# Six input buffers, a layernorm root on GpSimd, and a respread first stage

## What was changed

Six buffers for input tiles in place of three, three of them in memory that attention uses later. Mean and variance stay in six places; the root and its reciprocal become an addition of epsilon and a power with the exponent -0.5 on GpSimd, in both layernorms, where GpSimd then subtracts the mean and multiplies. The bias for the queries is scaled on VectorE before the fifth tile, not before the first, and ScalarE waits for the constants only ahead of the first key projection. `START` is changed, and the queries wait for one tile less.

```diff
@@ -135,10 +135,10 @@
 
 
 
-START = (0, 1, 2, ("v", 0), 3, 4, ("v", 1), ("k", 0, 0), 5, ("k", 1, 0), 6, ("v", 2), 7, 8,
-         ("v", 3), ("k", 0, 1), 9, ("k", 1, 1), 10, ("q", 0, 0), ("q", 1, 0), 11, ("v", 4), 12,
-         ("v", 5), ("k", 0, 2), 13, ("k", 1, 2), 14, ("v", 6), 15, ("v", 7), ("k", 0, 3),
-         ("k", 1, 3), ("q", 0, 1), ("q", 1, 1))
+START = (0, 1, ("v", 0), 2, 3, ("v", 1), ("k", 0, 0), 4, ("k", 1, 0), 5, ("v", 2), 6, 7, ("v", 3),
+         ("k", 0, 1), 8, ("k", 1, 1), 9, ("q", 0, 0), 10, ("q", 1, 0), 11, ("v", 4), 12, ("v", 5),
+         ("k", 0, 2), 13, ("k", 1, 2), 14, ("v", 6), 15, ("v", 7), ("k", 0, 3), ("k", 1, 3),
+         ("q", 0, 1), ("q", 1, 1))
 
 UNITS = tuple([("k", a, s) for a in range(2) for s in range(4)] + [("v", v) for v in range(8)]
               + [("q", a, t) for a in range(2) for t in range(2)])
@@ -146,6 +146,7 @@
 FILL = (3, 3, 4, 4, 5, 6, 7, 8)
 N_ITEM = HEADS * QT
 W7 = 7 * 16
+N_XT = 6
 
 
 class Plan:
@@ -315,7 +316,7 @@
     PB = [at(f"PB{i}", [128, 2048], BF16, B0 + 160 + 4 * i) for i in range(2)]
     PTT = [at(f"PTT{i}", [128, 16 * 256], BF16, B0 + 168 + 8 * i) for i in range(2)]
 
-    XT = [at(f"XT{i}", [128, 2048], F32, B0 + 128 + 8 * i) for i in range(3)]
+    XT = [at(f"XT{i}", [128, 2048], F32, B0 + o) for i, o in enumerate((128, 136, 144, 160, 168, 176))]
     XTM = [at(f"XTM{i}", [128, 2048], BF16, B0 + 152 + 4 * i) for i in range(2)]
     WKX = at("WKX", [128, NCH * 256], BF16, B0 + 184)
 
@@ -349,13 +350,18 @@
     GP = SC[:, 0:1024]
     UP = SC[:, 1024:2048]
 
-    EPSC = STAT[:, 63:64]
     MASK = CST[:, C_MASK:C_MASK + 256]
     pl = Plan()
 
+    def mv(k):
+        return STAT[:, 8 + 2 * (k % N_XT):10 + 2 * (k % N_XT)]
+
+    def rstd(k):
+        return STAT[:, 24 + k % 2:25 + k % 2]
+
     S_ = nc.alloc_semaphore
     d_id, d_cst, d_bo, d_ds = S_("d_id"), S_("d_cst"), S_("d_bo"), S_("d_ds")
-    d_x = [S_(f"d_x{i}") for i in range(3)]
+    d_x = [S_(f"d_x{i}") for i in range(N_XT)]
     d_w = {t: S_(f"d_w{t}") for t in "qkv"}
     d_wobf = S_("d_wobf")
     d_xl, d_xs = S_("d_xl"), S_("d_xs")
@@ -367,12 +373,12 @@
     d_out = S_("d_out")
     t_tp, t_pj, t_qk, t_av, t_wo = S_("t_tp"), S_("t_pj"), S_("t_qk"), S_("t_av"), S_("t_wo")
     t_gate, t_up, t_dn = S_("t_gate"), S_("t_up"), S_("t_dn")
-    v_eps, v_qb, v_bn, v_ag, v_ln = S_("v_eps"), S_("v_qb"), S_("v_bn"), S_("v_ag"), S_("v_ln")
+    v_qb, v_bn, v_ln = S_("v_qb"), S_("v_bn"), S_("v_ln")
     v_msk, v_mx, v_ri, v_pn, v_tp = S_("v_msk"), S_("v_mx"), S_("v_ri"), S_("v_pn"), S_("v_tp")
     v_wo, v_dd, v_h, v_ys = S_("v_wo"), S_("v_dd"), S_("v_h"), S_("v_ys")
-    s_sd, s_tp, s_pj, s_ex, s_os = S_("s_sd"), S_("s_tp"), S_("s_pj"), S_("s_ex"), S_("s_os")
+    s_tp, s_pj, s_ex, s_os = S_("s_tp"), S_("s_pj"), S_("s_ex"), S_("s_os")
     s_gd, s_ud, s_sg = S_("s_gd"), S_("s_ud"), S_("s_sg")
-    p_nm, p_bo = S_("p_nm"), S_("p_bo")
+    p_mh, p_ve, p_rt, p_nm, p_bo = S_("p_mh"), S_("p_ve"), S_("p_rt"), S_("p_nm"), S_("p_bo")
 
     N_PJ = len(UNITS)
     LN_X = NCH
@@ -398,10 +404,10 @@
 
     def sync_prog(e):
         for k in range(NCH):
-            if k >= 3:
-                e.wait_ge(p_nm, k - 2)
-            e.dma_start(out=XT[k % 3][:, :], in_=x_hbm[k * 128:(k + 1) * 128, :]
-                        ).then_inc(d_x[k % 3], 16)
+            if k >= N_XT:
+                e.wait_ge(p_nm, k - N_XT + 1)
+            e.dma_start(out=XT[k % N_XT][:, :], in_=x_hbm[k * 128:(k + 1) * 128, :]
+                        ).then_inc(d_x[k % N_XT], 16)
 
         e.wait_ge(t_pj, last_pj(0, "k"))
         e.dma_start(out=BOBC[:, :], in_=fpc("bo_row", 2048).partition_broadcast(128)
@@ -464,16 +470,24 @@
             e.dma_start(out=dst[:, :], in_=row2d(fpc(f"w{t}{p}", WBLK), 128)
                         ).then_inc(d_w[t], 16)
 
+        def root(k, n):
+            e.tensor_scalar_add(STAT[:, 28:29], mv(k)[:, 1:2], EPS).then_inc(p_ve, 1)
+            e.wait_ge(p_ve, n)
+            e.tensor_tensor(rstd(k), STAT[:, 28:29], STAT[:, 29:30], ALU.pow).then_inc(p_rt, 1)
+            e.wait_ge(p_rt, n)
+
+        e.memset(STAT[:, 29:30], -0.5).then_inc(p_mh, 1)
         weights("v", 0, WV)
         weights("k", 0, WKX)
         weights("q", 0, WQ)
+        e.wait_ge(p_mh, 1)
         for k in range(NCH):
             e.wait_ge(v_ln, k + 1)
+            root(k, k + 1)
             if k >= 2:
                 e.wait_ge(t_tp, pl.n_tp[("x", k - 2, 1)])
-            e.tensor_scalar(XTM[k % 2][:, :], XT[k % 3][:, :], STAT[:, 47 + k % 3:48 + k % 3],
-                            STAT[:, 53 + k % 3:54 + k % 3], op0=ALU.add, op1=ALU.mult
-                            ).then_inc(p_nm, 1)
+            e.tensor_scalar(XTM[k % 2][:, :], XT[k % N_XT][:, :], mv(k)[:, 0:1], rstd(k),
+                            op0=ALU.subtract, op1=ALU.mult).then_inc(p_nm, 1)
         for p in range(1, PAIRS):
             if p > 1:
                 e.wait_ge(t_pj, last_pj(p - 1, "k"))
@@ -498,13 +512,13 @@
                 i.then_inc(p_bo, 1)
         for j in range(QT):
             e.wait_ge(v_ln, LN_X + j + 1)
+            root(j, LN_X + j + 1)
             if j >= 2:
                 e.wait_ge(t_tp, pl.n_tp[("y", j - 2, 1)])
             for q in range(4):
                 i = e.tensor_scalar(YTM[j % 2][:, q * 512:(q + 1) * 512],
                                     YSL[j % 3][:, q * 512:(q + 1) * 512],
-                                    STAT[:, 47 + j % 3:48 + j % 3],
-                                    STAT[:, 53 + j % 3:54 + j % 3], op0=ALU.add, op1=ALU.mult)
+                                    mv(j)[:, 0:1], rstd(j), op0=ALU.subtract, op1=ALU.mult)
             i.then_inc(p_nm, 1)
         e.wait_ge(t_wo, 32)
         for j in range(6):
@@ -516,10 +530,6 @@
         e.wait_ge(d_yr, 96)
 
     def vector_prog(e):
-        e.memset(EPSC, EPS).then_inc(v_eps, 1)
-        e.wait_ge(d_cst, 16)
-        e.tensor_scalar_mul(QB[:, :], CST[:, C_BQ:C_BQ + 16], RS128).then_inc(v_qb, 1)
-
 
         def bn(k, q, src):
             i = e.bn_stats(BST[k % 3][:, 6 * q:6 * q + 6], src)
@@ -529,16 +539,15 @@
         def ln_finish(k, n):
             m = k % 3
             e.wait_ge(v_bn, n)
-            e.bn_aggr(MV[m], BST[m][:, 0:24]).then_inc(v_ag, 1)
-            e.wait_ge(v_ag, n)
-            e.tensor_scalar_mul(STAT[:, 47 + m:48 + m], MV[m][:, 0:1], -1.0)
-            e.wait_ge(s_sd, n)
-            e.reciprocal(STAT[:, 53 + m:54 + m], STAT[:, 50 + m:51 + m]).then_inc(v_ln, 1)
+            e.bn_aggr(mv(k), BST[m][:, 0:24]).then_inc(v_ln, 1)
 
         for k in range(NCH):
-            e.wait_ge(d_x[k % 3], 16 * (k // 3 + 1))
+            if k == 4:
+                e.wait_ge(d_cst, 16)
+                e.tensor_scalar_mul(QB[:, :], CST[:, C_BQ:C_BQ + 16], RS128).then_inc(v_qb, 1)
+            e.wait_ge(d_x[k % N_XT], 16 * (k // N_XT + 1))
             for q in range(4):
-                bn(k, q, XT[k % 3][:, q * 512:(q + 1) * 512])
+                bn(k, q, XT[k % N_XT][:, q * 512:(q + 1) * 512])
             ln_finish(k, k + 1)
 
         def wo_evac(w):
@@ -628,12 +637,6 @@
         e.dma_start(out=CST[:, :], in_=row2d(fpc("const", 128 * C_ALL), 128)
                     ).then_inc(d_cst, 16)
 
-        def std(k, n):
-            m = k % 3
-            e.wait_ge(v_ag, n)
-            e.activation(STAT[:, 50 + m:51 + m], MV[m][:, 1:2], AF.Sqrt, bias=EPSC
-                         ).then_inc(s_sd, 1)
-
         def pj_evac(p, u):
             e.wait_ge(t_pj, pl.n_pj[(p, u)])
             src = GEN[pl.gen_bank[("pj", p, u)]][:, :]
@@ -672,23 +675,20 @@
                        TP[(pl.n_tp[key] - 1) % 2][:, :].rearrange("p (c n) -> p c n", n=128)
                        ).then_inc(s_tp, 1)
 
-        e.wait_ge(v_eps, 1)
-        std(0, 1)
-        e.wait_ge(v_qb, 1)
         for u in START:
             if isinstance(u, int):
-                if u + 1 < NCH:
-                    std(u + 1, u + 2)
                 x_evac(u)
             else:
+                if u == ("k", 0, 0):
+                    e.wait_ge(d_cst, 16)
+                elif u == ("q", 0, 0):
+                    e.wait_ge(v_qb, 1)
                 pj_evac(0, u)
 
         def wo_side(w):
             j, d = divmod(w, 4)
             if d == 1 and j:
                 y_evac(j - 1)
-            if d == 3:
-                std(j, LN_X + j + 1)
 
         for n in range(N_ITEM + 1):
             if n < N_ITEM:
@@ -748,7 +748,7 @@
                 wait_gen_free(e, key)
                 if p == 0:
                     need = {"v": lambda: 2 * u[1] + 1, "k": lambda: 4 * u[2] + 3,
-                            "q": lambda: 8 * u[2] + 7}[u[0]]()
+                            "q": lambda: 8 * u[2] + 6}[u[0]]()
                     e.wait_ge(s_tp, pl.n_evac[("x", need, 1)])
             if u[0] == "v":
                 k = 2 * u[1] + q // 2
@@ -904,8 +904,6 @@
                 i.then_inc(t_dn, 1)
 
     BST = [at(f"BST{i}", [128, 24], F32, B0 + 204 + 0.09375 * i) for i in range(3)]
```

(2 more changed lines are left out.)

## The program it belongs to

```python
def _layernorm(x, axis=-1, eps=1e-5):
    m = jnp.mean(x, axis=axis, keepdims=True)
    v = jnp.var(x, axis=axis, keepdims=True)
    return (x - m) / jnp.sqrt(v + eps)
...
    x = x + _L0_attn_ref(_layernorm(x, axis=-1), L0_attn_Wqkv, L0_attn_bqkv, L0_attn_Wo, L0_attn_bo)
    x = x + _L0_ffn_ref(_layernorm(x, axis=-1), L0_ffn_gate_w, L0_ffn_gate_scale, L0_ffn_up_w, L0_ffn_up_scale, L0_ffn_down_w, L0_ffn_down_scale)
```

## The kernel as it stood

| | before |
|---|---|
| time, median of 3 runs | 2317.52 us (2317.2 to 2498.5) |
| time of the profiled execution | 2317.09 us |
| its span (slowest core; all: 2310.7 to 2315.5) | 2315.5 us |
| TensorE matmuls busy | 2232.5 us, 96% |
| VectorE, ScalarE, GpSimd busy | 916.1, 670.5, 118.7 us |
| TensorE on the chain that ended last | 93% |

### Profiler output for the unedited kernel

How to read it: one execution, slowest core, us unless ns; L and a number is a source line. 1 busy time by engine, 2 the same in 40 slices (tenths; PEclk the granted TensorE clock), 3 DMA queues, 4 the chain that set the end, 5 groups by cost and what they waited for, 6 DMA issues and landing times.

```text
span 2315.5 us, 32249 instructions; the slowest of 8 cores (2310.7 to 2315.5 us)
## 1 busy us (share of the span) xinstructions
PE 2232.5 (96%) x12736; PEld 1180.2 (51%) x12736; DVE 916.1 (40%) x1290; ACT 670.5 (29%) x758; POOL 118.7 (5%) x122
## 2 busy tenths in 40 slices
PE   3999999999999989999999999999999999999999
PEld 2647667576675744444444444444444444444444
DVE  3435555555555556422322322323323323323223
ACT  2533333333333333333032032132131231230320
POOL 2310010100102011200000000000000000000000
PEclk9999999999999989999999999999999999999999
DMA  8361431423415152241011011010010110110103
GB/s 222 132 143 37 92 77 37 94 40 85 92 28 118 61 198 107 83 164 55 14 55 41 14 55 41 28 55 28 28 60 23 41 55 14 43 67 1 55 28 146
DMA packets 23282, 159.61 MB, mean 69 GB/s; under 512 B 2784, under 2 KB 2912, under 8 KB 11488
## 3 DMA queue, kind: packets, MB, share of 16 engines
q1 hardware_dynamic: 18144, 117.45, 14.5%
q0 software_dynamic: 4704, 39.85, 9.5%
q10 hardware_dynamic: 288, 0.25, 0.0%
HBM read 168.03 MB, written 31.46 MB: 86 GB/s over the span
## 4 chain that ended last, share of the span: by engine, by line
PE 93%; DVE 2%; issue 1%; ACT 1%; DMA 1%; POOL 0%; DVEq 0%; ACTq 0%; POOLq 0%; SPq 0%
PE SC L860 38%; PE DN L899 19%; PE GEN L765 14%; PE GEN L756 9%; PE GEN L803 4%; PE TP L774 3%; PE GEN L848 3%; PE SC L822 3%; DMA CST<-f_blob 1%; DMA XT<-x_full 0%; DVE BST L525 0%; DVE STAT L582 0%; POOL XTM L474 0%; ACT PB L701 0%; DVE PB L590 0%
## 5 line engine op out<-in xcount | busy, mean ns | idle before, releaser
L860 PE MATMUL SC<-YF,GD 128*128 128x512 bf16 x2048 | 454.2, 380 | 1.7 <-ACT YF L671 1.7
L860 PE MATMUL SC<-YF,UD 128*128 128x512 bf16 x2048 | 452.6, 379 | 0.0
L899 PE MATMUL DN<-DDG,HBUF 128*128 128x512 bf16 x2048 | 444.6, 379 | 1.4 <-issue 0.6
L612 DVE SCALAR_TENSOR_TENSOR HBUF<-SC,CST,SIG 128x1024 bf16<-128x1024 f32 x64 | 82.2, 1284 | 669.3 <-PE SC L860 669.3
L860 PEld LDWEIGHTS SC<-YF,GD 128*128 128x128 bf16 x2048 | 200.6, 98 | 244.5 <-issue 4.0
L899 PEld LDWEIGHTS DN<-DDG,HBUF 128*128 128x128 bf16 x2048 | 200.2, 98 | 244.5 <-issue 5.1
L860 PEld LDWEIGHTS SC<-YF,UD 128*128 128x128 bf16 x2048 | 200.4, 98 | 241.7
L737 ACT ACTIVATE SIG<-SC,CST 128x1024 f32<-128x1024 f32 x64 | 71.3, 1113 | 714.1 <-PE SC L860 714.1
L701 ACT ACTIVATE PB<-SC,STAT 128x512 bf16<-128x512 f32 (+7 forms) x128 | 156.2, 1220 | 299.2 <-DVE STAT L582 299.1
L756 PE MATMUL GEN<-WV,XH 128*128 128x256 bf16 x2048 | 237.3, 276 | 1.8 <-ACT XH L661 1.8
L756 PEld LDWEIGHTS GEN<-WV,XH 128*128 128x128 bf16 x2048 | 200.2, 99 | 26.1 <-issue 1.9
(11 more groups left out here) (52 smaller groups left out, 1200.1 us busy)
## 6 DMA issues: line engine op xcount, KB each, us to landing
GUD<-u_blob SPq DMA_DIRECT2D x64, 768.0 KB, 4.3
XT<-x_full SPq DMA_DIRECT2D x16, 1024.0 KB, 6.8
WV<-f_blob POOLq DMA_DIRECT2D x8, 1024.0 KB, 8.4
WQ<-f_blob POOLq DMA_DIRECT2D x8, 1024.0 KB, 12.2
XBT<-x_full SPq DMA_DIRECT2D x8, 1024.0 KB, 4.9
wo_bf<-f_blob POOLq DMA_DIRECT2D x8, 1024.0 KB, 18.7
xb<-XBT SPq DMA_DIRECT2D x8, 1024.0 KB, 14.2
WO<-wo_bf SPq DMA_DIRECT2D x4, 2048.0 KB, 17.1
```

The lines of the kernel that those rows point to most:

```text
L860: i = e.matmul(ps[:, tg * 512:(tg + 1) * 512], W[ic % 2][:, c * 128:(c + 1) * 128], YF[tg][:, c * 512:(c + 1) * 512], start=(c == 0), stop ...
L899: i = e.matmul(DN[:, d * 512:(d + 1) * 512], HBUF[:, cc * 1024 + j * 128:cc * 1024 + (j + 1) * 128], DDG[cc // 4][:, (cc % 4) * 2048 + d * ...
```

## Timing with the edit

Run time went up by 2.9%.

The changed kernel took 2385.2 us against 2317.5 us: slower by a ratio of 1.029, with a 95% interval of 1.026 to 1.032.

| us | before | after | difference of the stretch that ends here |
|---|---|---|---|
| first matmul of the first attention | 134.0 | 174.9 | +40.9 |
| first matmul of the output projection | 823.7 | 861.5 | -3.1 |
| first matmul of gate and up | 977.5 | 1037.7 | +22.4 |
| first matmul of down | 1093.7 | 1161.1 | +7.2 |
| end of the span | 2315.5 | 2382.9 | 0.0 |

What follows compares the result with a forecast made beforehand. TensorE was taken as the limit outside the first stage and the output projection with the second layernorm. The sum was 2317.5 - 8 - 3, about 2307 us, between 2299 and 2316; within 2% had a chance of 0.97.

Steps and rivals of the forecast that it cites:

- 8 in the first stage: First stage (input loaded, normalised, transposed, projected): about 8 us gained, from about 6 us of TensorE's waits and 2 of clock.
- 3 in the output projection: Output projection with second layernorm: ScalarE's 11 table loads of 1.28 us go, taking 3 us off TensorE's wait.
- the two small operations of the root: GpSimd, both layernorms: under half a microsecond each, on an engine idle most of the time; no profile row.
- The strongest case for the other side: First stage: a power of several microseconds on GpSimd makes normalisation the pace; about 2322 us, no separate chance given.
- 8 were forecast: Start of first stage: VectorE's wait for constants until 19.1 us goes; first transposes may come some 8 us earlier.
- about 6 us of waits and 2 of slow clock: First stage: six buffers keep later tiles ready; about 6 of 11.8 us of waits go, fewer gaps return about 2.
- one of TensorE's waits, for OS: Output projection: TensorE waits 6.2 us for ScalarE's result OS; 3 us go, part of the wait being for the product.
- where the forecast had nothing move: Outside the first stage and the output projection with second layernorm: TensorE is the limit, so nothing moves.

## Afterwards

### Why the prediction was wrong

**The main cause: in this instruction GpSimd subtracts more slowly than it adds.** The change rewrote the normalisation from "add the negated mean, multiply" to "subtract the mean, multiply". With that, the instruction on a 128x2048 tile went from 2047 to 7244 ns, and on a 128x512 quarter from about 0.77 to 2.1 us. With the one word put back to add in the changed kernel, the instruction took 2047 ns and the kernel 2304.7 us, 80.5 less than the 2385.2 measured; with the one word changed to subtract in the kernel before, it took 7242 ns and the kernel 82.7 us more on cores 0 to 3. The rest of the change is worth 13 us the other way.

The Trainium skill (GPSIMD Engine Reference, section 3.1) gives 769 ns as measured for 512 elements in a tight loop; the trace has 767 to 775 ns for add and multiply at that size. The page counts 1.8 cycles at 1.2 GHz for an element there, by which 2048 elements would take an estimated 3.07 us; the trace has 2.05, so that the agreement holds for the one size only. Its section 4.1 calls operations with one input roughly line-rate; the add of 2048 elements in 2047 ns bears that out and the subtract, in 7244, doesn't, so here the measurement decides.

**The step that failed** is the one that was not taken. The forecast of 2307 us (2317.5, less 8 in the first stage and 3 in the output projection) priced what the change removed (constants, table loads) and the two small operations of the root that it added. It put the swap of add for subtract at nothing and so let the normalisation stand at its old 2 us, although the diff changes its operation and no row of the kernel before has a subtraction on GpSimd. The swap measured 5.2 us for each of sixteen tiles and 1.3 us for each quarter in the second layernorm.

**The strongest case for the other side** was that a power of several microseconds would make the normalisation the pace of the first stage, at 2322 us. The mechanism is what happened and the instruction was the wrong one: the power takes 0.57 us and the addition ahead of it 0.22 in the first stage (0.31 over all), against "under half a microsecond each". The pace of a tile became 8.4 us, 7.24 of it the subtraction, so that the sixteenth tile was normalised at 150.9 us, where the kernel before had it at 112.0, and the first attention began at 174.9 us for 134.0. The price of 2322 had 4.5 us for a first stage that lost 40.9, and it left out the second layernorm: the output projection took 176.2 us for 153.8, and 7.2 more were lost ahead of the first down matmul.

**The first stage, 8 us forecast:** with the subtraction out of the way it gained nothing: the first attention began at 135.3 us for 134.0 on the slowest cores, at 135.2 for 132.4 in the median of the cores. Two things were right. The first transposes came 12 us earlier (14.4 for 26.4 us; 8 were forecast), and little of that was worth anything, because the fourth tile still landed at 38.4 us (37.6 before). Two were wrong. Six buffers were to take out about 6 us of waits and 2 of slow clock: with three buffers in place of six, and the mean added, the kernel took 2303.0 and 2303.5 us for 2304.7, so nothing measurable hangs on them there. And the respread order, which the forecast did not price, costs about 4.5 us: five V units now wait 1.3 to 1.9 us for the copy of the tile transposed just before them, where one did, and the first two take 5.85 and 6.38 us for 4.31 and 4.52, the second of them at the lower clock. With the old order put back and the mean added the first attention came at 130.7 us (median of the cores; 132.4 before, 135.2 in the new order) and the kernel took 2299.9. What buffers, earlier start and root on GpSimd give the first stage together is thus under 2 us.

**The output projection, 3 us forecast:** the mechanism held and the size was too small. With the mean added, the stretch from its first matmul to the first gate matmul took 141.3 us for 153.8, a gain of 12.5. Of the parts of the change only the root touches this stretch, with the negation of the mean that falls away on VectorE beside it (0.15 us a tile). ScalarE's table loads there, 12 at 1283 ns before, come down to the last of them, for the feed-forward layer, which stays; this is the row of the run with the mean added, from 810 to 1000 us:

```profile
L737 ACT ACT_TABLE_LOAD x1 | 1.3, 1283 | 5.5 <-PE SC L860 5.5
```

The forecast read one of TensorE's waits, for OS, a result of ScalarE (6.2 us, now 0.7): it took 3 us of that to go, and 5.5 went. But the loads also held VectorE, which waited up to 1.5 us for a root (9.5 us for eight), with the evacuations of the projection (YSB, YSC) behind it in its queue. TensorE's waits for those, 5.8 us, went too. From 815 to 1060 us, before the change:

```profile
DVE STAT L536 <- ACT STAT L634: 9.5, 8, 1.5
...
PE GEN L848 <- DVE YSB L550: 3.2, 2, 1.9
PE GEN L848 <- DVE YSC L550: 2.6, 1, 2.6
```

None of the three is there with the root on GpSimd and the mean added. All of TensorE's waits that the profile lists in that stretch fell from 20.6 to 9.9 us, 10.7 of the 12.5; the way through VectorE is read from these waits and was not tried by a run of its own. The Trainium skill (ScalarE: Activation LUTs, "What ACT_TABLE_LOAD costs") has 1283 ns for a load, as the trace has, and about as much again for a drain, which no run here shows.

**The attention between them,** where the forecast had nothing move, became 2.7 us shorter on the slowest cores with the mean added (687.0 for 689.7). It goes with the root's place: the median over the cores is 688.7 us in the kernel before and 689.2 with subtract alone put into it, and 686.1 to 686.8 in every run that has the root on GpSimd, with three buffers or six and in either order. About 1.2 us of it lie at its start: ScalarE loaded the exponential's table at 135.8 us, TensorE waited 2.4 us for the first scores behind it, and without the load it waits 1.2 in two pieces. Where the rest lies is open.

So the sum for the change without the subtraction, 2307, lies close to the 2304.7 that it measured, but by luck, by errors that cancel: 9.3 us too much in the first stage (8 gained in the forecast, 1.3 lost in the run), 9.5 too little in the output projection, and the 2.7 of the attention.

### What to carry to other kernels

An arithmetic operation that the diff swaps for another of the same shape is a term of the sum, and on GpSimd the largest one here: keep the normalisation there as an addition of a negated mean, as the kernel before had it, and time an operation that no row has before a stage is built on it. The value of taking a table switch off ScalarE is found by following the in-order queues of the engines that wait for it, not by TensorE's one wait on ScalarE. A buffer more did not help here, where the DMA engines were full when the fourth tile was loaded (busy share 1.01 from 20 to 40 us with the mean added), and a matmul should not stand directly behind the transposes whose copy it needs.

### What the runs showed of the hardware that was not expected

- GpSimd's two-operation instruction with a scalar per partition took 7242 to 7244 ns with subtract in it, in either slot, and 2047 ns with add then multiply, on 128x2048 float32 to bfloat16. From the two sizes an element costs about 3.4 ns ((7244 - 2067) / 1536) for 0.83 ns ((2047 - 767) / 1536): the cost is in each element and not in a start. Why is open; no run here looks into it.
- A power of one value per partition costs GpSimd 0.57 us, and leaves what follows as fast as it was.
- A root on ScalarE holds a slow normalisation up further. With subtract put into the kernel before, GpSimd waited 16.4 us between normalisations for roots that stood in ScalarE's queue behind copies of TensorE's results (one tile's statistics were there at 63.4 us, its root ran at 73.2); in the changed kernel, with the root on GpSimd, it waited 4.4 us for statistics between normalisations. The two kernels differ in buffers and order too, and no run separates these there.
